# Row maxima of the attention stages run on across the heads' borders, in five parts

### What does this kernel compute?

```python
scores = jnp.einsum('bhqd,bhkd->bhqk', Q, K) / jnp.sqrt(jnp.float32(d_k))
causal = jnp.tril(jnp.ones((S, S), dtype=bool))          # S = 4096
scores = jnp.where(causal, scores, -jnp.inf)
attn = jax.nn.softmax(scores, axis=-1)
out = jnp.einsum('bhqk,bhkd->bhqd', attn, V)
```

### What was edited?

The 144 jobs of a head are put in another order, in five parts by tiles of queries: tiles 0 to 15, then 28 to 31, 24 to 27, 20 to 23 and 16 to 19, which is the order in which the second pass comes to them (from its rounds 0, 4, 8, 12 and 16). Each part has its own merge, transpose ("turn"), split, store and semaphore; the turn comes two jobs after the part's last job and takes a PSUM buffer like a job. The jobs are spread evenly, by columns, over 36 rounds, and a head's jobs begin 23.5 rounds ahead of its own second pass, so the last ones run within its first 12.5 rounds. Parts 0 and 1 are stored while the head before is in its second pass, parts 2 to 4 in the head's own, behind the load of head h+2. At the start of a stage the jobs of the first 23.5 rounds run alone.

```diff
+MAX_PARTS = [range(0, 16), range(28, 32), range(24, 28), range(20, 24), range(16, 20)]
+PART_FROM = [0, 4, 8, 12, 16]
+LAG = 2
+
+
 def first_pass_jobs():
 
-    jobs = []
-    for qt in range(TILES):
-        keys = (qt + 1) * P
-        for n, k0 in enumerate(range(0, keys, BANK)):
-            width = min(BANK, keys - k0)
-            last = k0 + width == keys
-            jobs.append((qt, k0, width, qt * P - k0 if last else None, n))
-    return jobs
+    jobs, due = [], []
+    for n, part in enumerate(MAX_PARTS):
+        for qt in part:
+            keys = (qt + 1) * P
+            for piece, k0 in enumerate(range(0, keys, BANK)):
+                width = min(BANK, keys - k0)
+                last = k0 + width == keys
+                jobs.append((qt, k0, width, qt * P - k0 if last else None, piece))
+                due = [(wait - 1, of) for wait, of in due]
+                if due and due[0][0] == 0:
+                    jobs.append(("turn", due.pop(0)[1]))
+        due.append((LAG, n))
+    return jobs + [("turn", n) for _, n in due]
...
-    J = len(jobs) + 1
+    J = len(jobs)
+    turns = [j for j, job in enumerate(jobs) if job[0] == "turn"]
+    ends = [max(j for j, job in enumerate(jobs) if job[0] in part) for part in MAX_PARTS]
     R, T = len(rounds), 4 * len(rounds)
 
 
-    work = [sum(job[2] for job in jobs[:j + 1]) for j in range(len(jobs))]
-    job_end = [sum(w <= work[-1] * min(1.0, (g + 1) / R / 0.88) for w in work) for g in range(R)]
+
+    LEAD = 23.5
+    columns = [0 if job[0] == "turn" else job[2] for job in jobs]
+    begun = [sum(columns[:j]) / sum(columns) * R - LEAD for j in range(J)]
+    ahead = sum(t < 0 for t in begun)
+    ready = sum(j < ahead for j in turns)
...
-            def store_shift(h):
-                sp.wait_ge(first_read, h.past(J, J))
-                for row, part in ((ROWS, shift_hi), (ROWS + 1, shift_lo)):
-                    sp.dma_start(q_rows[row:row + 1, h.slot, :].rearrange("o (t q) -> o t q", t=TILES),
-                                 part[:, :]).then_inc(shift_stored, DMA)
+            def store_shift(h, n):
+                part = MAX_PARTS[n]
+                sp.wait_ge(first_read, h.at(J, FS + turns[n] + 1))
+                for row, half in ((ROWS, shift_hi), (ROWS + 1, shift_lo)):
+                    sp.dma_start(q_rows[row:row + 1, h.slot, part.start * P:part.stop * P]
+                                 .rearrange("o (t q) -> o t q", t=len(part)),
+                                 half[0:len(part), n, :]).then_inc(shift_stored[n], DMA)
...
+                for n in range(ready, len(MAX_PARTS)):
+                    store_shift(h, n)
                 store_out(h, 0)
                 if not last:
-                    store_shift(h.next(1))
+                    for n in range(ready):
+                        store_shift(h.next(1), n)
...
+                slot = (h.r * J + j) % FS
+                pe.wait_ge(first_read, h.at(J, j + 1))
+                if jobs[j][0] == "turn":
+                    n = jobs[j][1]
+                    part = MAX_PARTS[n]
+                    pe.wait_ge(max_ready, h.at(len(MAX_PARTS), n + 1))
+                    pe.transpose(first_ps[0:len(part), slot, 0:P], neg_max[:, part.start:part.stop],
+                                 ident_f[:, :]).then_inc(first_ready, 1)
+                    return
                 qt, k0, width, diagonal, _ = jobs[j]
-                pe.wait_ge(first_read, h.past(J, max(0, j - FS + 1)))
...
+            def shift_there(h, n):
+                pe.wait_ge(shift_stored[n], h.past(2 * DMA, 2 * DMA))
 
             def step(h, last):
 
-                n, j = h.next(1), len(jobs) + 1 if last else 0
-                if not last:
-                    pe.wait_ge(loaded[n.slot], n.filled(LOADED))
+                n, j = h.next(1), ahead
                 for g in range(R):
-                    if j == len(jobs):
-                        turn_maxima(n)
-                        j += 1
+                    m, t0 = (h, 4 * g + 4) if g + 1 < R else (n, 0)
+                    if g + 1 in PART_FROM:
+                        shift_there(h, PART_FROM.index(g + 1))
                     if g + 1 == R and not last:
-                        pe.wait_ge(shift_stored, n.past(2 * DMA, 2 * DMA))
-                    m, t0 = (h, 4 * g + 4) if g + 1 < R else (n, 0)
+                        shift_there(n, 0)
+
+                    def jobs_due(j, place):
+                        while begun[j % J] + R * (j >= J) <= g + place / 5 and not (last and j >= J):
+                            if j == J:
+                                pe.wait_ge(loaded[n.slot], n.filled(LOADED))
+                            first_job(n if j >= J else h, j % J)
+                            j += 1
+                        return j
+
                     for i in range(4):
-                        j = job_if_due(n, j, j < job_end[g])
+                        j = jobs_due(j, i if i < 2 else i + 1)
                         if i == 2:
                             times_v(h, g)
-                            j = job_if_due(n, j, j < job_end[g])
+                            j = jobs_due(j, 3)
                         if g + 1 < R or not last:
                             scores(m, t0 + i)
-                    while j < job_end[g]:
-                        j = job_if_due(n, j, True)
+                while j < J + ahead and not last:
+                    first_job(n, j - J)
+                    j += 1
...
-                for j, (qt, _, width, _, piece) in enumerate(jobs):
+                for j, job in enumerate(jobs):
+                    slot = (h.r * J + j) % FS
                     dve.wait_ge(first_ready, h.at(J, j + 1))
-                    nc.vector.reduce_max(piece_max[:, qt, piece:piece + 1], first_ps[:, j % FS, 0:width],
+                    if job[0] == "turn":
+                        n = job[1]
+                        rows = len(MAX_PARTS[n])
+                        turned = first_ps[0:rows, slot, 0:P]
+                        dve.wait_ge(shift_stored[n], h.past(2 * DMA, 0))
+                        nc.vector.tensor_copy(shift_hi[0:rows, n, :], turned).then_inc(hi_ready, 1)
+                        dve.wait_ge(hi_ready, h.at(len(MAX_PARTS), n + 1))
+                        nc.vector.tensor_tensor(shift_lo[0:rows, n, :], turned, shift_hi[0:rows, n, :],
+                                                ALU.subtract).then_inc(first_read, 1)
+                        continue
+                    qt, _, width, _, piece = job
+                    nc.vector.reduce_max(piece_max[:, qt, piece:piece + 1], first_ps[:, slot, 0:width],
                                          AX.X).then_inc(first_read, 1)
-                dve.wait_ge(first_read, h.past(J, J - 1))
-                nc.vector.tensor_reduce(neg_max[:, :], piece_max[:, :, :], AX.X, ALU.max,
-                                        negate=True).then_inc(max_ready, 1)
-                dve.wait_ge(first_ready, h.at(J, J))
-                dve.wait_ge(shift_stored, h.past(2 * DMA, 0))
-                nc.vector.tensor_copy(shift_hi[:, :], first_ps[0:TILES, 0, 0:P]).then_inc(hi_ready, 1)
-                dve.wait_ge(hi_ready, h.at(1, 1))
-                nc.vector.tensor_tensor(shift_lo[:, :], first_ps[0:TILES, 0, 0:P], shift_hi[:, :],
-                                        ALU.subtract).then_inc(first_read, 1)
+                    if j in ends:
+                        part = MAX_PARTS[ends.index(j)]
+                        dve.wait_ge(first_read, h.at(J, FS + j + 1))
+                        nc.vector.tensor_reduce(neg_max[:, part.start:part.stop], piece_max[:, part.start:part.stop, :],
+                                                AX.X, ALU.max, negate=True).then_inc(max_ready, 1)
```

More of the change, by code:

```diff
@@ L156, in attention @@
         neg_max = sb("neg_max", [P, TILES], F32)
-        shift_hi = sb("shift_hi", [TILES, P], BF16)
-        shift_lo = sb("shift_lo", [TILES, P], BF16)
+        shift_hi = sb("shift_hi", [16, len(MAX_PARTS), P], BF16)
+        shift_lo = sb("shift_lo", [16, len(MAX_PARTS), P], BF16)
         first_ps = ps("first_ps", [P, FS, BANK])
@@ L168, in attention @@
         hi_ready = sem(f"{tag}_hi_ready")
-        shift_stored = sem(f"{tag}_shift_stored")
+        shift_stored = [sem(f"{tag}_shift_stored{n}") for n in range(len(MAX_PARTS))]
         second_ready = sem(f"{tag}_second_ready")
@@ L206, in step @@
                     load(h.next(2))
+                for n in range(ready, len(MAX_PARTS)):
+                    store_shift(h, n)
                 store_out(h, 0)
                 if not last:
-                    store_shift(h.next(1))
+                    for n in range(ready):
+                        store_shift(h.next(1), n)
                 store_out(h, 1)
             sp.sem_inc(acc_read, 2)
-            begin_at_one(sp, first_read, shift_stored, *out_stored)
+            sp.sem_inc(first_read, FS)
+            begin_at_one(sp, *shift_stored, *out_stored)
             load(Head(0, 0))
```

(20 more changed lines are left out.)

### Where does the old version spend its time?

One profiled execution on the slowest core, in us unless ns is written; L12 is line 12 of the kernel. 1 busy time (PEld: TensorE's weight loads), 2 busy tenths in 40 slices (PEclk: granted clock), 3 DMA queues, 4 the chain that ended last, 5 costly groups with the idle time before them and its releaser, 6 DMA issues. The chain is left out here.

```text
span 6337.9 us, 169186 instructions
## 1 busy us (share of the span) xinstructions
PE 5662.7 (89%) x63492; PEld 3385.3 (53%) x63492; DVE 4182.0 (66%) x6934; ACT 2696.5 (43%) x5424; POOL 1260.9 (20%) x681
## 2 busy tenths in 40 slices
PE   7599999999995986999999999969888989688789
PEld 3245555555553652555555555446554555466655
DVE  5688898888853236888898888332345622899822
ACT  1047776777771221676776777702221111000011
POOL 1497900000000111000000000001221000677700
PEclk9789999999997996899999999979999999777799
DMA  5412201001003133101001010031101110100010
GB/s 175 139 50 79 76 29 33 25 27 33 19 6 121 33 102 102 31 19 33 29 22 33 19 33 19 5 113 37 37 13 58 37 48 27 35 20 20 10 45 27
DMA packets 216611, 288.34 MB, mean 45 GB/s; under 512 B 17186, under 2 KB 188196, under 8 KB 207140
## 3 DMA queue, kind: packets, MB, share of 16 engines
q1 hardware_dynamic: 198180, 246.14, 12.5%
q0 software_dynamic: 4064, 25.18, 1.2%
q10 hardware_dynamic: 13600, 6.56, 0.4%
HBM read 183.19 MB, written 94.11 MB: 44 GB/s over the span
## 5 line engine op out<-in xcount | busy, mean ns | idle before, releaser
L357 DVE TENSOR_REDUCE a_piece_max<-a_first_ps 128x1 f32<-128x512 f32 (+3 forms) x4608 | 2643.4, 639 | 490.1 <-PE a_first_ps L240 457.4
L329 ACT ACTIVATE a_exps<-a_second_ps 128x512 f32<-128x512 f32 (+3 forms) x4608 | 2242.3, 566 | 1109.5 <-PE a_second_ps L240 1105.8
L240 PE MATMUL a_first_ps<-a_k_rows,a_q_rows 96*32 96x512 bf16 (+3 forms) x18432 | 2063.2, 379 | 140.4 <-DMA a_v_cols<-v_cols 99.0
L240 PE MATMUL a_second_ps<-a_q_rows,a_k_rows 98*32 98x512 bf16 (+3 forms) x18432 | 1893.9, 365 | 36.1 <-ACT a_exps L329 26.4
L276 PE MATMUL a_acc_ps<-a_exps,a_v_cols 128*32 128x512 f32 (+3 forms) x9216 | 1244.9, 561 | 1.5 <-issue 1.0
L240 PEld LDWEIGHTS a_first_ps<-a_k_rows,a_q_rows 96*32 96x32 bf16 x18432 | 683.0, 96 | 783.3 <-DVE a_piece_max L357 401.2
L240 PEld LDWEIGHTS a_second_ps<-a_q_rows,a_k_rows 98*32 98x32 bf16 x18432 | 735.0, 97 | 597.6 <-ACT a_exps L329 272.7
L894 POOL MEMSET m_spread<- 16x256 f32 x2 | 0.6, 302 | 2814.4 <-POOLq L1966 2814.4
L1040 PE MATMUL f_up_ps<-f_xt,f_wi 128*128 128x512 f32 x896 | 408.5, 599 | 6.6 <-DMA f_bias_out<-in_L_ffn_down_bias_dram 6.6
L276 PEld LDWEIGHTS a_acc_ps<-a_exps,a_v_cols 128*32 128x32 f32 x9216 | 357.5, 110 | 97.4 <-ACT a_exps L329 4.5
L1051 PE MATMUL f_y_ps<-f_wd,f_act_t 128*128 128x256 f32 x1792 | 392.1, 379 | 0.0
(11 more groups left out here) (216 smaller groups left out, 5471.8 us busy)
## 6 DMA issues: line engine op xcount, KB each, us to landing
v_cols<-p_v_tiles SPq DMA_DIRECT2D x16, 1024.0 KB, 6.9
a_v_cols<-v_cols SPq DMA_DIRECT2D x32, 512.0 KB
f_raw<-x SPq DMA_DIRECT2D x32, 512.0 KB, 4.6
q_parts<-p_parts SPq DMA_DIRECT2D x32, 384.0 KB, 2.7
k_parts<-p_parts SPq DMA_DIRECT2D x32, 384.0 KB, 2.7
a_q_rows<-q_parts SPq DMA_DIRECT2D x32, 384.0 KB
a_k_rows<-k_parts SPq DMA_DIRECT2D x32, 384.0 KB
x<-f_y SPq DMA_DIRECT2D x24, 512.0 KB, 3.2
```

The source lines that it names most:

```text
L240: done = pe.matmul(out[c:c + 32], left[:, c:c + 32], right, start=start, stop=stop, tile_position=(0, c))
L329: nc.scalar.activation(exps[:, t % NE, start:BANK], second_ps[:, t % NS, start:BANK], ACT.Exp, scale=HD ** -0.5).then_inc(exp_ready, 1)
L357: nc.vector.reduce_max(piece_max[:, qt, piece:piece + 1], first_ps[:, j % FS, 0:width], AX.X).then_inc(first_read, 1)
```

### What were the times without the change?

| what | us |
|---|---|
| time, median of 3 (lowest to highest) | 6338.74 (6333.15 to 6342.98) |
| the profiled execution: its time, its span | 6339.66, 6337.9 |
| TensorE busy, VectorE busy, ScalarE busy | 5662.7, 4182.0, 2696.5 |
| start of the merge of maxima (L360): first head, fourth, eighth, last of all | 369.8, 660.0, 1057.0, 4024.3 |
| stretch from 277 to 370, first head's jobs alone: VectorE busy | 80.43 |
| one merge of maxima, one cast (L364), one subtraction (L366) on VectorE | 0.42, 0.28, 0.28 |

### What was expected?

The prediction took VectorE and TensorE together to bound the dense part of a head. From 6339 us it took 170 (120 for the gap, 50 at stage ends) and added 364 for the wait: about 6530 us, range 6140 to 6620.

### Did it help?

The edit cost 6.0% of the run time.

The changed kernel takes 6716.84 us (median of 4, 6708.04 to 6721.62) against 6337.72 us before: 1.0596 times as long (95% interval 1.0578 to 1.0615), 379 us more. The forecast was 6530 us, in a range up to 6620 us: the direction was right, the size was not.

The account below looks back on a forecast made before the run.

Parts of the forecast that it names:

- The wait behind the load: Ahead of round 8, part 2's store queues behind the load's tail: TensorE stands some 13 us a head, 364 us together.
- The gain from filling VectorE's gap: Behind a head's last maximum: 7.5 us of VectorE starving removed, some 4 us of turns added; 120 us won over 30 heads.
- The ends of the stages: First head's maxima running alone: 33 us less; last head: about 8 us back; 50 us won in two stages.
- The other side: Store's descriptors pass on engines the load's tail leaves free, no head waits: about 6165 us; chance of faster 0.30.

### Why was the prediction right in direction and wrong in size?

The main cause of the loss: the load of the next head but one is issued just ahead of the store of the maxima of query tiles 24 to 27, in the same queue. Its transfers with outermost dimensions of 3 and 2 leave a tail of 15 to 20 us on about two of the 16 DMA engines (share 0.11 to 0.17); cut so that all 16 carry it, the load ended 17 us after its first issue instead of 28 to 29, and the kernel took 6379.7 us. The store, 1 KB a half, waits behind that tail; TensorE needs it for round 8 and stands 14 us in a head, with all engines idle. Issuing the load behind these stores and changing nothing else brought the kernel from 6716.8 to 6334.5 us, the time of the kernel before (6335.5 us in the same series; ratio 1.0, 0.9991 to 1.001).

**The wait behind the load: right.** The prediction set it at 13 us in each of 28 heads, 364 us, from the load's end 31 us and TensorE's need 19 us after the head's start. The stop came 18 us into a head and took some 14 us (5 to 10 us where the loop of three heads turns, and 17 and 24 us in the second and third heads of the first attention); putting the load behind the stores gave 382 us back. That 364 and 382 lie so close is partly luck. The profile names 327.9 us in 27 waits for the store, one of them of 2.1 us only: in the first head of each stage the load is issued before the second pass begins, and hardly anything or nothing is lost, so 26 heads paid and not 28, with 12.5 us each on the mean. The other 54 us were in no term of the sum. They go with the stops: a head with a load and no loop's edge takes 113.1 us where one without takes 96.9, 16.2 us more for a wait of about 14 us. Part of the difference is the clock: after such a stop TensorE ran at 0.50 of its clock for about 4 us. No run separates the rest.

**The gain from filling VectorE's gap: wrong, and the step that failed.** The prediction took the 7.5 us in a head in which VectorE starves as time to be won, less 4 us for four more turns: 120 us over 30 heads (105 us without its rounding up). But VectorE over nine tenths busy was not the limit: TensorE was busy through the gap as well. In the kernel before, in the 6 us around one head's gap, TensorE was busy 5.63 us and VectorE 0.82 us (the first and the third figure that has a count behind it):

```profile
1060.00:1066.00 6.00, 5.63 (x142) 3.70 (x144) 0.82 (x3) 5.04 (x16) 0.00 (x0) 1.00 0.02 4
```

With every maximum taken over half the columns in the kernel before, VectorE's busy share fell from 88% to 62% and a head went from 95.7 to 94.6 us only. Taking some 25 us of work a head off VectorE was thus worth about 1 us. With the load moved behind the stores, the gap filled and no wait for a store left, the changed kernel's heads take 96.8 to 96.9 us: where 4 us a head were to be won, 1.1 to 1.2 us were lost. TensorE waits 1.0 us once a head for a merge of maxima, which is about that much. The wait falls some 33 us into a head, at the last of the five turns, which the code puts directly behind its part's last job, with no two jobs between as the other four have. That this turn is the whole loss was not tried.

**The ends of the stages: right, but spent.** Forecast were 50 us: 33 us less ahead of the first head in each stage, 8 us more in the last. With the load moved, the time from the first job to the end of the first head fell from 185.7 to 154.1 us and from 185.3 to 154.1 us, and the last heads grew from 82.6 to 87.4 us: 53 us won. The 14 heads between, of each stage, gave it back: together 31.5 us more in the first attention and 18.5 us in the second. Of that 1.1 to 1.2 us a head is the difference of heads away from the loop's edges; the rest stands at these edges and in a stop of TensorE in the second of the three heads of most turns (1.7 us in the two that were read), where it waits for VectorE's maxima and VectorE stands 2.7 us for no cause that the profile names.

**The sum.** Forecast: -170 and +364. Measured: -1 for the rest of the change (by the profiled executions 53 us won at the ends of the stages, 50 us lost in the heads between) and +382 for the wait. The range's upper end, 6620 us, rested on the gain being real, and so lay 97 us short: the same sum without the 170 us gives 6703 us. The other side, that the store's descriptors would find free engines and no head would wait, came only in part: of the eight packets of one store two went at once and the last two behind the load's last packet, and TensorE needs all eight.

### What carries over to other kernels?

A small transfer that an engine waits for must not be issued behind a bulk load in the same queue unless the load has landed by then; put it ahead, or cut the load so that its outermost dimension fills all 16 DMA engines. Idle time of an engine beside one that is busy all through was no gain here: before planning on it, halve the idle engine's work once and see if the pace moves. When a schedule brings a result nearer to its use, price the whole way of the result, queue included, against the new distance.

### What did the runs show of the hardware?

- Seven transfers, 2.1 MB together, took 28 to 29 us from the first issue to the last packet; cut into thirteen, twelve of them of 16 rows, they took 17 us, with the DMA engines' share at 0.98 to 0.99. That this gave only 125 to 130 GB/s at full share was not expected; cause not tried.
- Two stores of 1 KB, issued behind the load on its queue, had their last packet over 20 us after their issue; issued on ScalarE's queue while the load ran, they had it about 5 us after. Stores of 4 KB landed in 2.3 to 2.5 us where no load ran.
- With all engines idle for some 14 us, the granted clock went from 1.00 to 0.50 (2.4 to 1.2 GHz) within the stop and was back at 1.00 about 4 us after TensorE's return.
